# Laying stacked queries and keys by groups of heads, and six products of constants behind the means of three norms

## The chip, the cores and the metric

The kernel runs on one Trainium2 chip with all 8 cores. Each core computes one of the eight sequences (512 tokens, 128 features) and no core waits for another. The metric is the device time in microseconds of the slowest core. Besides TensorE (PE), VectorE (DVE), ScalarE (ACT) and GpSimd (POOL), a core has a sync engine (SP); SP, ACT and GpSimd issue transfers.

## The reference, cut to what matters

```python
x = L0_attn_x                                   # (8, 512, 128)
h = _layernorm(x) * (1 + ca) + sa
x = x + ga * attention0(h)                      # 16 heads of 8 features, rope, softmax over 512 keys
h = _layernorm(x) * (1 + cb) + sb
# L0_ffn: two more norms, a mix, then the experts
n = layer_norm(h, g1, be1)
y = h + n + (n @ mix_w + mix_b)
n = layer_norm(y, g2, be2)
probs = softmax(n @ router_w); combine = top_2(probs)
x = x + gb * (y + sum_e combine[e] * (silu(n @ w1[e] + b1[e]) @ w2[e] + b2[e]))
x = x + ga1 * attention1(...)                   # attention over the 4 heads of a token
x = x + gb1 * six_layers(...)                   # 16 heads of 64, window 32, gated feed-forward
```

All is float32. Attention 0 splits q and k into three bfloat16 parts each, whose nine products sum to the float32 score; the row maximum is subtracted inside the same product, as three further rows.

## The kernel before

Features lie on the 128 partitions, tokens on the free axis. The work around the change is `attention0` (lines 238 to 717) and `norms_and_mix` (from line 719); then come the experts, attention 1 and the six layers, which fill the span from about 200 us on. Every engine's order is written out by hand, with semaphores between engines.

**Start of attention 0.** Norm, projections, rope. VectorE sums q and k (`add_parts`), ScalarE rounds them to bfloat16 parts (`parts`), VectorE subtracts (`first_rest`, `last_part` at L627). `spill` (L314, on SP) writes each of the 3 parts of q and k to a scratch in HBM. `lay` reads them back in nine combinations: `qs[0:72, x, head, token]` holds on 72 partitions, for each feature, three copies of q's parts against each of k's parts. SP lays q (L325) and ACT lays k (L329), each in two halves of 8 heads; q in one transfer per half that repeats its source three times, k in three of 24 partitions. A piece is 8 heads of 512 tokens in bfloat16, 8 KB in one run.

**Scores.** There are NS = 64 pairs of a head and a block of 128 queries, in NG = 4 groups of GH = 4 heads (group g has the heads g, g + 4, g + 8, g + 12) by TT = 4 blocks, GS = 16 in a group. For each n TensorE computes the scores once with queries on the partitions (`largest`), VectorE takes the row maximum (`maximum`, L640), and LAG = 24 steps later TensorE computes them transposed (`scores`, L477), ScalarE takes the exponential (L551) and TensorE multiplies by v (`weighted`, L493). The first EARLY = 24 `largest` work in float32 on masked 32-row slices and need no `qs` (L456); the others read `qs` (L459) and wait, at n = 24, for all halves of q and k. When a group's maxima are known, VectorE splits them in three parts (`split_maxima`), TensorE turns them (`turn_maxima`, L409, at steps 18, 34, 50 and 66), ScalarE takes them (`take_maxima`), and SP writes them with three transfers into the partitions 72 to 74 of `qs` (L380, the "correction rows"); `scores` waits for these at each group's start. In a step, `largest` comes first, then `scores`. `ring` has 5 banks of PSUM, 3 for maxima and 2 for scores once both run.

**GpSimd** clears buffers, loads `ident`, waits for all lays and then issues small loads for later stages.

**Norms.** A `Norm` works in two halves of 256 tokens: TensorE centers by a product with a constant (L165), ScalarE squares (L170), TensorE takes the mean by a product (L174), ScalarE takes logarithm and exponential (L180, L183), VectorE multiplies and scales (L187, L192). `norms_and_mix` runs three of them in a row, with the product by `mix_w` (L748) behind the second; then its block ends and the experts' stage begins at L855, with its first product on picked weights at L842.

## Time and profile before

| | us |
|---|---|
| median of 3 runs | 695.73 |
| the three runs | 681.52, 695.73, 701.14 |
| the profiled execution | 679.99 |
| its span, slowest core (core 2) | 677.9 |
| its fastest core (core 0) | 668.3 |

The span is the time from a core's first to its last instruction; the profiled execution's own time contains 2.1 us around it. The clock in the rows is the one granted to TensorE, as a share of 2.4 GHz; it has the two levels 1.00 and 0.50. A float32 product is recorded as two passes, so that "x4" stands for two products.

### The profile page before, as it was taken

Reading aid. Unit: us, or ns where it says so; the run is one execution under the profiler, and the core shown is the slowest. Engines: PE = TensorE matmul, PEld = TensorE weight load, DVE = VectorE, ACT = ScalarE, POOL = GpSimd, SP = SyncE. Lnnn points to the kernel's source line nnn. Section 1 sums busy time; section 2 is a strip of 40 time slices with the busy share of each in tenths; the row PEclk is TensorE's granted clock in tenths of the full one; section 3 lists DMA queues with packets and bytes.
Section 4 is the critical chain, followed back from the end, with each engine's and each line's share of the span. In section 5 each row is a group of like instructions: output and inputs, shape, how many; then the busy total and the mean of one; then the engine's idle time right before and its main releaser. Section 6 shows DMA issues by size and latency. Waiting matters only on the chain.

```text
span 677.9 us, 14784 instructions; the slowest of 8 cores (668.3 to 677.9 us)
## 1 busy us (share of the span) xinstructions
PE 620.2 (91%) x5695; PEld 413.9 (61%) x5700; DVE 474.2 (70%) x836; ACT 468.5 (69%) x826; POOL 354.8 (52%) x233
## 2 busy tenths in 40 slices
PE   6988977999787689999998999999999999999885
PEld 4622234444356267677776777677767686777674
DVE  3977614301367979797979788797979797979942
ACT  3146753544362577988887897979797988888773
POOL 5020000012113978586857778587768785858630
PEclk9669987899999899999999999999999999999998
DMA  5540081840000020130106010422024100401020
GB/s 135 140 68 3 5 251 42 226 149 0 0 2 1 0 49 2 31 115 6 45 1 175 34 48 2 110 98 49 1 80 130 44 5 14 98 2 49 1 55 9
DMA packets 31084, 38.58 MB, mean 57 GB/s; under 512 B 12529, under 2 KB 23415, under 8 KB 29959
## 3 DMA queue, kind: packets, MB, share of 16 engines
q1 hardware_dynamic: 29663, 35.78, 19.3%
q10 hardware_dynamic: 648, 1.44, 0.9%
q0 software_dynamic: 704, 0.42, 0.6%
q8 instruction: 46, 0.75, 0.4%
q14 instruction: 23, 0.19, 0.1%
HBM read 27.39 MB, written 1.05 MB: 42 GB/s over the span
## 4 chain that ended last, share of the span: by engine, by line
PE 47%; ACT 8%; issue 7%; POOL 4%; DVE 2%; ACTq 0%; POOLq 0%; DVEq 0%
PE la_wide_banks L1573 11%; PE la_banks L1633 7%; PE la_banks L1604 7%; PE la_banks L1646 7%; PE la_banks L1612 6%; PE la_banks L1590 5%; ACT la_qb L1832 2%; ACT L1903 2%; ACT la_ff_gate L1911 1%; POOL la_qkn L1769 1%; ACT la_pn L1858 1%; ACT la_kt L1843 1%; POOL la_t L1759 1%; PE la_banks L1663 1%; PE la_banks L1657 1%
## 5 line engine op out<-in xcount | busy, mean ns | idle before, releaser
L1777 POOL TENSOR_TENSOR la_pr<-la_pr,la_max 128x512 f32<-128x512 f32 x48 | 61.0, 1271 | 80.5 <-DVE la_max L1977 80.5
L1573 PE MATMUL la_wide_banks<-la_wqkv,xa 128*128 128x512 f32 x192 | 91.2, 598 | 5.1 <-issue 2.7
L1769 POOL TENSOR_TENSOR la_qkn<-la_t,la_rn 128x1024 f32<-128x1024 f32 x48 | 91.9, 1914 | 3.7 <-issue 1.9
L1759 POOL TENSOR_TENSOR la_t<-la_t 128x1024 f32<-128x1024 f32 x36 | 85.2, 2366 | 15.5 <-DVE la_t L1955 15.5
L1783 POOL TENSOR_TENSOR la_pn<-la_pn,la_rsum 128x768 f32<-128x768 f32 x48 | 70.6, 1471 | 16.1 <-DVE la_rsum L1984 14.5
L1877 ACT ACTIVATE la_pt<-la_banks 96x512 f32<-96x512 f32 (+1 forms) x96 | 53.0, 592 | 15.6 <-PE la_banks L1612 15.4
L1858 ACT ACTIVATE la_pn<-la_pr 64x512 f32<-64x512 f32 x96 | 60.3, 628 | 5.0 <-POOL la_pr L1777 3.8
L1950 DVE TENSOR_TENSOR la_t<-la_wide_banks,la_cs 128x1024 f32<-128x1024 f32 x48 | 58.1, 1210 | 5.7 <-ACT la_sq L1810 5.3
L1955 DVE TENSOR_TENSOR la_t<-la_wide_banks,la_cs 128x512 f32<-128x512 f32 x96 | 61.4, 681 | 0.0
L1982 DVE TENSOR_REDUCE la_sum<-la_pn 128x8 f32<-128x768 f32 x48 | 45.6, 950 | 19.1 <-ACT la_pn L1858 18.2
L1932 DVE TENSOR_REDUCE la_ss_floored<-la_sq 128x16 f32<-128x1024 f32 x48 | 58.3, 1214 | 0.7
L1604 PE MATMUL la_banks<-la_kt,la_qb 128*64 128x64 f32 x1536 | 52.5, 224 | 6.8 <-ACT la_kt L1843 6.0
L1604 PEld LDWEIGHTS la_banks<-la_kt,la_qb 128*64 128x64 f32 x1536 | 48.3, 138 | 16.6 <-ACT la_kt L1843 12.5
L1832 ACT ACTIVATE la_qb<-la_banks 64x512 f32<-64x512 f32 x96 | 56.5, 589 | 1.9 <-PE la_banks L1590 1.0
L1612 PE MATMUL la_banks<-square,la_pn 128*96 128x128 f32 (+1 forms) x384 | 54.8, 275 | 2.2 <-POOL la_pn L1783 1.4
L1612 PEld LDWEIGHTS la_banks<-square,la_pn 128*96 128x96 f32 (+1 forms) x384 | 42.6, 134 | 22.2 <-issue 16.5
L1590 PE MATMUL la_banks<-square,la_qkn 128*128 128x128 f32 x384 | 52.0, 278 | 3.1 <-POOL la_qkn L1769 3.1
L1590 PEld LDWEIGHTS la_banks<-square,la_qkn 128*128 128x128 f32 x384 | 43.6, 142 | 15.2 <-issue 8.6
L1810 ACT ACTIVATE la_sq<-la_wide_banks 128x1024 f32<-128x1024 f32 x48 | 49.2, 1024 | 4.8 <-PE la_wide_banks L1573 4.1
L1573 PEld LDWEIGHTS la_wide_banks<-la_wqkv,xa 128*128 128x128 f32 x192 | 32.9, 191 | 29.7 <-issue 26.5
L1646 PE MATMUL la_banks<-la_os,la_wo 128*128 128x128 f32 x384 | 47.7, 277 | 0.8 <-ACT la_os L1885 0.8
L1646 PEld LDWEIGHTS la_banks<-la_os,la_wo 128*128 128x128 f32 x384 | 44.7, 192 | 3.4 <-ACT la_os L1885 3.4
(263 smaller groups left out, 1180.3 us busy)
## 6 DMA issues: line engine op xcount, KB each, us to landing
la_wqkv<-in_L_ffn_Wqkv SPq DMA_DIRECT2D x6, 1536.0 KB, 7.9
la_vp<-la_vn SPq DMA_DIRECT2D x24, 256.0 KB, 3.3
la_wo<-in_L_ffn_Wo SPq DMA_DIRECT2D x6, 512.0 KB
la_vp<-la_vn SPq DMA_DIRECT2D x24, 128.0 KB, 2.7
moe_w<-in_L_ffn_w SPq DMA_DIRECT2D x1, 2048.0 KB, 9.6
la_w<-in_L_ffn_W SPq DMA_DIRECT2D x6, 341.0 KB
a_stacked<-a_scratch_q SPq DMA_DIRECT2D x2, 576.0 KB
a_stacked<-a_scratch_k ACTq DMA_DIRECT2D x6, 192.0 KB
```

Of the source, the lines that this page charges most:

```text
L1573: mm = pe.matmul(to[:, half, :], x, me.wqkv[:, w, at:at + BANK], start=True, stop=True)
L1590: tr = pe.transpose(to[:, P * j:P * j + P], qkn[:, m, at:at + P], S.ident[:, :])
L1604: mm = pe.matmul(to[r:r + HALF, HALF * p:HALF * p + HALF], qb[:, n % 2, p, w, :], kt[:, p, at:at + 2 * WIN], start=True, stop=True, skip_g ...
L1612: tr = pe.transpose(to[0:keys, P * j:P * j + P], pn[:, (2 * n + u) % 4, NPAIR // 2 * v + j, 0:keys], S.ident[:, :])
L1646: mm = pe.matmul(to[:, 0:P], me.wo[:, layer_of(n) % 2, p, :], os_[:, n % 2, p, :], start=(p == 0), stop=(p == NPAIR - 1))
L1759: pool.tensor_tensor(t1[:, m, :], t1[:, m, :], t2[:, m, :], ALU.add).then_inc(sem["rotated"], 1)
L1769: pool.tensor_tensor(qkn[:, m, :].rearrange("p (h d) -> p h d", h=H2), t1[:, m, :].rearrange("p (h d) -> p h d", h=H2), rn[:, m, :].unsque ...
L1777: pool.tensor_tensor(pr[:, u, :, :], pr[:, u, :, :], mx[:, i, :].unsqueeze(2).broadcast_to([P, NPAIR, 2 * WIN]), ALU.subtract).then_inc(se ...
L1783: pool.tensor_tensor(pn[:, i, :, keys], pn[:, i, :, keys], rs[:, i, :].unsqueeze(2).broadcast_to([P, NPAIR, 3 * WIN]), ALU.mult).then_inc( ...
L1832: ins = act.activation(qb[r, n % 2, 4 * g:4 * g + 4, :, WIN * half:WIN * half + WIN], mid[r, j, :].rearrange("p (a w t) -> p a w t", a=4, ...
L1858: ins = act.activation(pn[r, i, :, at:at + 2 * WIN], pr[r, u, :, :], ACT.Exp, scale=QK_SCALE)
L1955: ins = dve.tensor_tensor(to2[:, :, to], raw[:, :, other], cs[:, w, 1, i, m, to].unsqueeze(1).broadcast_to([P, H2, hd]), ALU.mult)
```

## The change

In attention 0:

- `lay` works by groups of 4 heads instead of halves of 8, and `qs` is ordered by group: place GH * g + j holds head NG * j + g. Each lay, of q too, is now NP = 3 transfers, so q and k have 12 each. The four heads of a group are not neighbours in the scratch, so a piece is one head's 512 tokens, 1 KB. q's transfers write every third of the 72 partitions, k's 24 in a row.
- Three semaphores per operand: for group 0, group 1, and groups 2 and 3 together. `largest` waits for its own group's at n = 24, 32 and 48, `scores` for group 0 at its start.
- The two subtractions of `last_part` move from VectorE to GpSimd, between the load of `ident` and the waits for the lays.
- In a step `scores` comes ahead of `largest`. `turn_maxima(0)` moves from step 18 to step 20.
- A correction row's target in `qs` is now one run.
- Semaphores are joined: those of v and the modulation, of the two loads of `wmod` (one wait for both ahead of all ten modulation products), and two in attention 1.

In `norms_and_mix`, TensorE issues six products of constants (`ident` by the centering and mean matrices, 256 columns, float32) behind the means of each of the three norms, into a part of PSUM that nothing reads.

```diff
-    HEADS = [slice(0, H0 // 2), slice(H0 // 2, H0)]
-    LAYS = [1, NP]
-    stacked = [[core.sem(f"a0_stacked_{'qk'[x]}{part}") for part in range(len(HEADS))] for x in range(2)]
+    LAYS = NP
+    stacked = [[core.sem(f"a0_stacked_{'qk'[x]}{part}") for part in ("0", "1", "23")] for x in range(2)]
+    STACKED = [(0, 16 * LAYS), (1, 16 * LAYS), (2, 2 * 16 * LAYS), (2, 2 * 16 * LAYS)]
...
-        def lay(eng, x, part):
-            heads = HEADS[part]
-            cols = slice(T * heads.start, T * heads.stop)
-            to = qs[0:KR, x, heads, :].rearrange("p h t -> p (h t)")
-            if x == 0:
-                rows = scratch[x].rearrange("d i h t -> (i d) (h t)")[:, cols]
-                eng.dma_start(to, rows.unsqueeze(1).broadcast_to([NP * HD0, NP, rows.shape[1]])).then_inc(stacked[x][part], 16)
-            else:
-                rows = scratch[x].rearrange("d i h t -> (d i) (h t)")[:, cols]
-                for i in range(NP):
-                    eng.dma_start(to[NP * HD0 * i:NP * HD0 * (i + 1), :], rows).then_inc(stacked[x][part], 16)
+        def lay(eng, x, g):
+            for r in range(NP):
+                rows = slice(r, KR, NP) if x == 0 else slice(NP * HD0 * r, NP * HD0 * (r + 1))
+                heads = scratch[x].rearrange("d i (j g) t -> (i d) g j t" if x == 0 else "d i (j g) t -> (d i) g j t", g=NG)[:, g, :, :]
+                eng.dma_start(qs[rows, x, GH * g:GH * (g + 1), :], heads).then_inc(stacked[x][STACKED[g][0]], 16)
...
@@ gpsimd
-                for part in range(len(HEADS)):
+                for x in range(2):
+                    pool.wait_ge(sm["split_step"], REST[x])
+                    pool.wait_ge(sm["cast_step"], SECOND_PART[x])
+                    pool.tensor_tensor(parts[:, x, 2, :], rest[:, x, :], parts[:, x, 1, :], ALU.subtract).then_inc(sm["last_step"], 1)
+                for g in range(NG):
                     for x in range(2):
-                        pool.wait_ge(stacked[x][part], 16 * LAYS[x])
+                        i, count = STACKED[g]
+                        pool.wait_ge(stacked[x][i], count)
...
@@ sync
                 sp.wait_ge(sm["spilled_q"], 16 * NP)
-                for part in range(len(HEADS)):
+                for part in range(NG):
                     lay(sp, 0, part)
...
@@ largest
-                    if n == EARLY:
-                        pe.wait_ge(sm["ones_ready"], 16)
-                        for part in range(len(HEADS)):
-                            for x in range(2):
-                                pe.wait_ge(stacked[x][part], 16 * LAYS[x])
+                    if n == EARLY or n > EARLY and n % GS == 0:
+                        for x in range(2):
+                            i, count = STACKED[g]
+                            pe.wait_ge(stacked[x][i], count)
...
@@ scores
                     if n == 0:
                         pe.wait_ge(sm["max_ready"], EARLY)
+                        pe.wait_ge(sm["ones_ready"], 16)
+                        for x in range(2):
+                            i, count = STACKED[0]
+                            pe.wait_ge(stacked[x][i], count)
...
@@ tensor
                 for step in range(NS + LAG):
-                    if step < NS:
-                        largest(step)
-                    if step == GS:
-                        pe.wait_ge(ident_loaded, 16)
                     n = step - LAG
                     if n >= 0:
                         scores(n)
+                    if step < NS:
+                        largest(step)
+                    if n >= 0:
                         if n % QB == QB - 1 and n > QB:
                             weighted(n // QB - 1)
                         if n % GS == 7 and n > GS:
                             turn_out(n // GS - 1)
-                    if step >= GS and step % GS == 2 and step // GS <= NG:
+                    if step == GS + RING - 1:
+                        pe.wait_ge(ident_loaded, 16)
+                        turn_maxima(0)
+                    if step >= 2 * GS and step % GS == 2 and step // GS <= NG:
                         turn_maxima(step // GS - 1)
...
@@ vector
                 for x in range(2):
                     first_rest(x)
-                for x in range(2):
-                    last_part(x)
                 add_bias()
...
@@ norms_and_mix
-        pm = core.ps(ctx, "mix_ps", [P, HALVES, BANK])[:, :, 0:HT]
+        mix_ps = core.ps(ctx, "mix_ps", [P, HALVES, BANK])
+        pm, unread = mix_ps[:, :, 0:HT], mix_ps[:, 0, HT:]
+        constant = S.square[:, 0:2, :].rearrange("p n m -> p (n m)")
...
+                def keep_busy(count):
+                    for _ in range(count):
+                        pe.matmul(unread, S.ident[:, :], constant, start=True, stop=True)
...
                     for i in range(HALVES):
                         norm.mean(pe, i)
+                    keep_busy(6)
```

## Rows read from the trace of the kernel before

**Rows 1.** The page, busy us of each engine

```profile
PE 620.2 (91%) x5695; PEld 413.9 (61%) x5700; DVE 474.2 (70%) x836; ACT 468.5 (69%) x826; POOL 354.8 (52%) x233
```

**Rows 2.** Spans and mean granted TensorE clock of two cores

```profile
core 0: 668.3 us, clock 0.972
...
core 2: 677.9 us, clock 0.960
```

**Rows 3.** Timeline, core 2, 20 to 41 us: start, us, engine, line, operation

```profile
20.26 0.69 DVE L627 TENSOR_TENSOR a_parts<-a_rest,a_parts 128x512 bf16<-128x512 f32 x1
...
22.39 9.65 DVE L640 TENSOR_REDUCE a_max<-a_ring 128x1 f32<-128x512 f32 x16
...
24.02 1.68 SPq L325 DMA_DIRECT2D a_stacked<-a_scratch_q  x2
24.73 3.02 ACTq L329 DMA_DIRECT2D a_stacked<-a_scratch_k  x6
...
35.02 1.93 SPq L380 DMA_DIRECT2D a_stacked<-a_parts  x3
...
36.41 3.08 DVE L640 TENSOR_REDUCE a_max<-a_ring 128x1 f32<-128x512 f32 x5 [1.31 <-PE a_ring L456]
40.81 0.10 PEld L459 LDWEIGHTS a_ring<-a_stacked 128*128 128x128 bf16 x1 [4.31 <-issue]
```

**Rows 4.** Windows, core 2: stretch, busy us by engine, clock, DMA share, GB/s

```profile
24.50:38.50 14.00, 13.20 (x41) 7.55 (x38) 12.48 (x26) 0.59 (x1) 0.00 (x0) 0.50 0.72 166
```

**Rows 5.** Windows, core 2, norms and first experts

```profile
95.30:105.50 10.20, 8.04 (x17) 4.24 (x16) 2.41 (x5) 3.40 (x9) 0.00 (x0) 0.50 0.46 136
...
115.80:122.60 6.80, 6.80 (x13) 3.37 (x13) 5.09 (x22) 3.31 (x5) 0.00 (x0) 0.50 0.82 221
```

**Rows 6.** Windows, core 0, the norms

```profile
98.30:110.60 12.30, 6.45 (x21) 3.18 (x21) 6.54 (x16) 6.12 (x16) 0.06 (x1) 1.00 0.25 69
```

**Rows 7.** DMA queues, core 2, 24 to 41 us: packets, MB, share of 16 engines

```profile
q10 hardware_dynamic: 216, 1.18, 31.5%
q1 hardware_dynamic: 240, 1.23, 29.0%
```

**Rows 8.** DMA queues, core 2: 17 to 24 us, then 86 to 99 us

```profile
q1 hardware_dynamic: 816, 0.75, 40.6%
...
q1 hardware_dynamic: 1909, 3.87, 95.8%
```

**Rows 9.** The page, costliest groups: busy us, mean ns, idle before

```profile
L1777 POOL TENSOR_TENSOR la_pr<-la_pr,la_max 128x512 f32<-128x512 f32 x48 | 61.0, 1271 | 80.5 <-DVE la_max L1977 80.5
```

**Rows 10.** Timeline, core 2, around 80 us: the last group's correction rows

```profile
78.52 1.80 SPq L380 DMA_DIRECT2D a_stacked<-a_parts  x3
...
81.48 0.55 PEld L477 LDWEIGHTS a_ring<-a_stacked 128*128 128x128 bf16 x4 [1.34 <-DMA a_stacked<-a_parts]
```

**Rows 11.** Timeline, core 2: first projections, then the norms

```profile
10.66 6.71 PE L389 MATMUL a_ring<-h,a_wqk 128*128 128x256 f32 x16 [1.31 <-DVE h L192]
...
99.40 1.91 PE L174 MATMUL norm_ps<-norm_work,square 128*128 128x256 f32 x4
...
102.38 2.08 PE L165 MATMUL norm_ps<-h,square 128*128 128x256 f32 x4 [1.07 <-DVE h L192]
...
115.13 0.21 PE L855 MATMUL ex_router<-square,rt_b 32*128 32x32 f32 x1 [2.43 <-PEq L731]
```

**Rows 12.** Timeline, core 0: the norms

```profile
97.14 1.13 PE L174 MATMUL norm_ps<-norm_work,square 128*128 128x256 f32 x4
...
99.76 1.51 PE L165 MATMUL norm_ps<-h,square 128*128 128x256 f32 x4 [1.49 <-DVE h L192]
...
110.58 0.21 PE L855 MATMUL ex_router<-square,rt_b 32*128 32x32 f32 x1 [2.33 <-PEq L731]
```

**Rows 13.** Line L842, core 2, then core 0: ns min/median/max, first and last start

```profile
L842 PE MATMUL ex_pc<-ex_comb,pick x8: 376/381/381, 128.1 to 174.2; 96*128 96x512 bf16 x8
...
L842 PE MATMUL ex_pc<-ex_comb,pick x8: 376/381/382, 121.8 to 168.0; 96*128 96x512 bf16 x8
```

## What the change does to the time

> **What bounds the kernel now.** I read the page first, for the shares: TensorE is busy 91% of the profiled span, mostly in the six last layers, which the change leaves alone [rows 1]. So the whole effect lies in the first 130 us of 678. Then the cores: the slowest, core 2, takes 677.9 us, core 0 only 668.3, and core 2 has the lower mean clock [rows 2]. The metric is the slowest core, so the sums below are made for core 2, with core 0 as the picture of a core at full clock.
>
> The timeline of core 2 from 20 to 41 us shows the place of the first part. VectorE takes maxima while the stacked operands `qs` are laid by SP and ACT; the first product that reads `qs` (L459) starts at 40.81 after 4.31 us in which TensorE had nothing else to do, although the 24th maximum was done at 39.49 (36.41 + 3.08) and the correction rows had been issued from 35.02 [rows 3]. The lays end last there. In 24.5 to 38.5 us the DMA engines are busy 0.72 of 16, close to 12 of 16 without a pause: it is their throughput and not the issue that sets the end [rows 4].
>
> The second part lies at 96 to 128 us: three norms in a chain TensorE, ACT, VectorE, TensorE, in which TensorE waits, and whose clock in core 2 is at the lower level (0.50, 1.2 GHz) for 10.2 us [rows 5], in core 0 at 1.00 (2.4 GHz) [rows 6].
>
> **First part: lays by groups.** Before, 2 lays of q and 6 of k carry 8 KB pieces; after, 12 and 12 carry pieces of 1 KB, 96 in a lay, with the same 2.36 MB.
>
> - Duration of the lays. In 24 to 41 us the two queues are busy 31.5% and 29.0% of 16 engines: 0.605 x 16 x 17 = 165 engine-us for 288 pieces of 8 KB, 0.071 us per KB; over 12 engines 13.7 us [rows 7]. The nearest price below is that of the spills, 1 KB packets: 0.406 x 16 x 7 = 45.5 us for 0.75 MB, 0.062 us per KB, which gives 2304 x 0.062 / 12 = 11.9 us. The bound above: each 1 KB piece as dear as a 2 KB packet of the experts' weights, 0.958 x 16 x 13 / 1909 = 0.104 us, so 20.0 us [rows 8]. I take 13.7 us, as the source, the target and the traffic are the same.
> - Number of engines. The share of 0.72 is that of 12 engines nearly without a pause [rows 4]; a lay of k still has the 24 partitions that it had, so I keep 12. The Trainium skill (DMA: Bandwidth & Descriptors, "Why a DMA increments its semaphore by 16 and not by 1") says that a DMA uses the largest number up to 16 that divides the slowest dimension of both sides. By that rule 24 rows give 12 engines before and after, and cutting the lays brings no more; the trace agrees before (0.72 of 16). The rule leaves the sum as it is.
> - The last part moves to GpSimd. VectorE is rid of 2 x 0.69 = 1.4 us [rows 3]. GpSimd's nearest instruction of that size takes 1.27 us; q's ends at about 20.3 + 1.3 = 21.6 instead of 20.95 (20.26 + 0.69), k's behind it at 22.9 instead of some 0.8 behind q's, 21.8; so k's last spill and with it ACT's lays start 1.1 us later [rows 3, 9]. As a bound below, as fast as VectorE: nothing; above, twice that row: 2.5 us more. The ident load in front of it in GpSimd's queue, and the waits behind it for the lays, have slack.
> - What waits for what now. The first scores, placed ahead of the next maximum, need group 0 (a quarter of the lays, 3.4 us, so in by 30), 24 maxima and the correction rows; the next maximum needs group 1. Groups 2 and 3 have 8 steps more. SP issues 12 lays instead of 2: at the 0.64 us of each of its three row transfers (1.93 / 3) this is 7.7 us, from 24.0 to about 32, and ACT's 12 at 0.5 (3.02 / 6) are done at 32, ahead of their next duty, the correction rows, at 35.02 - 1.4 = 33.6 [rows 3]. But the correction rows stand in SP's queue behind all 12 lays of q, so they land only after q's share. With q about 1 us ahead of k on shared engines, q ends at about 39, and the product starts about 0.9 us behind: 39.5 to 40.
> - Floors. VectorE starts 1.4 us earlier; two products more ahead of `turn_maxima(0)` take away part of the 1.31 us wait: 39.49 - 1.4 - 1.0 = 37.1. The rows: last issue near 35.0, plus 1.7 us as for group 3 (the third of three issues begins at about 79.7 and TensorE takes the rows up at 81.48), make 36.7 [rows 10]. So the start lies between 37.1 and, with the 20 us, 44.3; I take 39.5, **1.3 us earlier** than 40.81. The other reorderings (scores before maximum, joined semaphores, one wait for both modulation weights) change no work: the steady loop has the same eight products, weights and exps.
>
> **Second part: six products behind each pair of means.** Each is a 128x128 by 256 float32 product, two passes: 12 passes. The 16 such passes at 10.66 took 6.71 us, 0.42 each [rows 11]. I take that for the lower level, as the dearer case, and half of it, 0.21, for the higher. A burst is 2.5 us at full clock and 5.0 at half. It hides only while TensorE would wait.
>
> - Core at full clock (core 0): the means end at 98.27 and the next product starts at 99.76, so 1.5 us are cover and 1.0 is late [rows 12]. The second norm has the same instructions between, 1.0 again. Behind the third, the experts' stage waits for both halves and the end of the block, so more is covered: 0.3. Sum +2.3 us.
> - Core 2: the means end at 101.31 and the next product is due at 102.38 [rows 11]. All at half clock the burst would be late by 5.0 - 1.1 = 3.9; I take 1.8, between its two ends, with the clock rising within it: before, it rose at 105.5, after TensorE had been busy 8.04 of 10.2 us [rows 5], and the burst fills the gaps. Then 1.0 and 0.3: +3.1. What full clock gives back: from the end of the means to the first product of the experts' stage (L855) core 2 takes 115.13 - 101.31 = 13.82 us, core 0 110.58 - 98.27 = 12.31, so 1.5 come back [rows 11, 12]. From L855 to the first pick product (L842) it is 128.1 - 115.13 = 12.97 against 121.8 - 110.58 = 11.22: 1.75 at least, up to 3.4 as half the 6.8 us that core 2 spends there at 0.50 [rows 5, 11 to 13]; I take 2.6. Net 3.1 - 1.5 - 2.6 = **-1.0 us**.
>
> **Sum.** -1.3 - 1.0 = -2.3 us on core 2. The profiled execution took 679.99 us (2 us of it around the span), so 677.7. The three runs shown have their median at 695.73 and reach from 681.52 to 701.14; the profiled one is at their lower edge. On the median the forecast is 693.
>
> **Rivals.**
> 1. The clock gives nothing back: the cores that are slowest next time are at full clock anyway, and pay +2.3: 2.3 - 1.3 = +1.0, 696.7. For it: core 0 [rows 6]. Against: the slowest core has the low clock [rows 2].
> 2. Slower: the bursts run at the lower level. For it: in 24.5 to 38.5 us TensorE is busy 13.2 of 14 us, and the clock stays at 0.50 [rows 4]. Then 3.9 + 3.5 + 2.7 = +10.1, less 1.3: +8.8, 704.5. It decides from a lateness over 2.7 us for the three bursts together on a core that gains nothing. Against: in the norms themselves TensorE was busy 8.0 of 10.2 us, and then the clock did rise [rows 5].
> 3. The lays come in at the floor (the spills' price, or 96 pieces over 16 engines, 13.7 x 12 / 16 = 10.3 us): 37.1, -3.7; with -1.0 together -4.7, 691.0.
> 4. Pieces of 1 KB are dear (0.104): 44.3, +3.5, less 1.0: +2.5, 698.2. The correction rows behind q's lays would show it.
>
> **Chances.** Forecast 0.50, rival 1 0.22, rival 2 0.07, rival 3 0.13, rival 4 0.08. The low end is the lowest run less the floor of both parts (3.7, and 3.0 with a clock that rises at once): 681.5 - 6.7 = 675. The high end is the median plus 3.5 and 2.3: 701. All cases stay within 2% (13.9 us), about what a measurement of this kernel can tell from no change. Beyond it lie only rival 2 with rival 4 on one side and the spread between runs on either: faster 0.06, within 0.88, slower 0.06.
>
> **What would show it.** The first product on `qs` at 39.5 (37.1 and 44.3 are rivals 3 and 4), and the wait ahead of it put down to the correction rows and no longer to the lays; VectorE's first maximum at 21.0; GpSimd's two subtractions near 1.3 us each; the DMA share still near 0.75 in the lays. In the norms: 12 passes near 0.21 us each, the next product 1 us late in cores at full clock, and the clock at 1.00 from the second norm into the experts in all cores. A clock of 0.50 there would prove rival 2; a difference beyond 7 us between the profiled executions would mean that something outside these two places moved.

## The result and the profile after

| | before | after |
|---|---|---|
| median, us | 688.62 (4 runs) | 700.62 (4 runs) |
| lowest and highest, us | 680.11, 701.14 | 697.77, 701.53 |
| ratio after to before, 95% interval | | 1.0311 [1.0257, 1.0366]: slower |
| profiled execution, us | 679.99 | 697.77 |
| its slowest core, its fastest, us | 677.9, 668.3 | 696.0, 672.3 |

The forecast was 693.0, no change beyond 2%. The median after lies inside the range (675 to 701), but the kernel became slower: by 1.7% between the medians, by 3.1% in the ratio. One thing has to be said for the numbers to be read rightly: in some executions of either kernel pairs of cores run for a while at a granted clock of 0.81, and such executions end near 690 to 700 us where others end near 680, so that the ratio sets 702.0 us (two executions after, with cores at 0.81) against 680.8 (two before, without), and the experiments below compare the two kinds apart.

The stretch at 0.81, a third level beside the 1.00 and 0.50 of the rows before, is what the profile after shows first. Spans and mean granted clock, four cores of the changed kernel:

```profile
core 2: 679.2 us, clock 0.965
...
core 4: 696.0 us, clock 0.928
core 5: 695.8 us, clock 0.925
core 6: 672.6 us, clock 0.970
```

Six cores end at 672 to 679 us, where those of before ended at 668 to 678 [rows 2]; only 4 and 5 take 696. The page of core 4, busy time and the clock in 40 slices of 17.4 us:

```profile
PE 641.8 (92%) x5736; PEld 427.6 (61%) x5736; DVE 473.1 (68%) x834; ACT 468.9 (67%) x826; POOL 356.9 (51%) x235
...
PEclk9669999888868788999999999999999999999999
```

TensorE is busy 21.6 us longer than in [rows 1]. Some 8.7 us of that are the bursts, the six products behind each pair of means (3.23 + 2.75 + 2.75 in core 2); with them core 2 is busy only 1.5 us longer than before. The rest is the clock: nine slices in a row, from the eighth on, stand at 8 or lower. The windows show the level, for core 4 (stretch, length, busy us and count of PE, PEld, DVE, ACT, POOL, granted clock, DMA share, GB/s):

```profile
118.00:130.00 12.00, 11.17 (x34) 5.57 (x35) 7.38 (x35) 7.74 (x12) 0.07 (x1) 0.91 0.89 254
130.00:190.00 60.00, 58.62 (x116) 24.48 (x114) 7.30 (x10) 21.39 (x33) 8.85 (x7) 0.81 0.22 67
190.00:290.00 100.00, 85.89 (x778) 58.42 (x779) 68.12 (x115) 52.92 (x90) 52.25 (x39) 0.78 0.04 9
290.00:640.00 350.00, 345.91 (x3865) 257.44 (x3864) 292.15 (x466) 297.11 (x524) 255.27 (x158) 1.00 0.21 55
```

and for core 2 of the same execution:

```profile
118.00:130.00 12.00, 11.43 (x43) 6.61 (x42) 8.28 (x35) 7.84 (x14) 0.42 (x1) 1.00 0.45 110
130.00:190.00 60.00, 55.05 (x135) 24.66 (x136) 11.37 (x24) 26.57 (x44) 9.81 (x8) 1.00 0.31 96
190.00:290.00 100.00, 87.15 (x954) 60.74 (x954) 79.22 (x130) 63.42 (x109) 61.08 (x45) 0.97 0.06 14
```

From 130 to 190 us core 4 finishes 116 matmuls where core 2 finishes 135, from 190 to 290 it finishes 778 against 954; from 290 on they are level. What one instruction costs stands in the line of the experts' second products, core 2, then core 4:

```profile
L853 PE MATMUL ex_py<-ex_hs,moe_w x64: 590/592/592, 130.9 to 180.0; 128*128 128x512 f32 x64
```
```profile
L853 PE MATMUL ex_py<-ex_hs,moe_w x64: 698/698/701, 127.8 to 187.9; 128*128 128x512 f32 x64
```

592 against 698 ns: 64 x 0.106 = 6.8 us on this line alone. The first pick product is L844 here, core 2, then core 4:

```profile
L844 PE MATMUL ex_pc<-ex_comb,pick x8: 376/381/381, 130.6 to 176.8; 96*128 96x512 bf16 x8
```
```profile
L844 PE MATMUL ex_pc<-ex_comb,pick x8: 423/437/438, 127.5 to 184.0; 96*128 96x512 bf16 x8
```

From it to the end, core 4 takes 696.0 - 127.5 = 568.5 us and core 2 679.2 - 130.6 = 548.6 us. These 20 us lie behind both places of the change, in code that it leaves alone but for two joined semaphores in attention 1.

**The two places themselves.** The timeline of core 2, the lays:

```profile
19.82 2.26 POOL L344 TENSOR_TENSOR a_parts<-a_rest,a_parts 128x512 bf16<-128x512 f32 x2 [4.80 <-ACT a_parts L586]
...
20.79 9.65 DVE L636 TENSOR_REDUCE a_max<-a_ring 128x1 f32<-128x512 f32 x16 [0.25 <-PE a_ring L451]
...
23.48 9.95 SPq L321 DMA_DIRECT2D a_stacked<-a_scratch_q  x12
24.46 10.74 ACTq L321 DMA_DIRECT2D a_stacked<-a_scratch_k  x12
...
35.25 0.59 ACT L558 ACTIVATE a_parts<-a_turned 12x512 bf16<-12x512 f32 x1 [14.11 <-issue]
35.55 1.89 DVE L636 TENSOR_REDUCE a_max<-a_ring 128x1 f32<-128x512 f32 x3 [0.86 <-PE a_ring L451]
35.86 1.94 SPq L377 DMA_DIRECT2D a_stacked<-a_parts  x3
45.22 0.11 PEld L476 LDWEIGHTS a_ring<-a_stacked 128*128 128x128 bf16 x1 [11.18 <-DMA a_stacked<-a_parts]
```

The maxima are done at 37.44, 2.05 us earlier than before [rows 3], but the first product on `qs` starts at 45.22 in place of 40.81, and TensorE's weight loads stand idle for it 11 us instead of 4.3. The wait is now put down to the correction rows. DMA queues of core 2, 23 to 46 us (packets, MB, share of 16 engines):

```profile
q1 hardware_dynamic: 1478, 1.33, 30.7%
q10 hardware_dynamic: 1296, 1.18, 26.9%
```

0.576 x 16 x 23 = 212 engine-us for 2.51 MB, where [rows 7] had 165 in its stretch for 2.41. The windows of core 2, after and then before, show that the transfers also begin more thinly (the last two figures are the DMA share and GB/s):

```profile
24.00:32.00 8.00, 8.00 (x28) 5.87 (x24) 7.79 (x18) 0.00 (x0) 0.00 (x0) 0.50 0.42 93
32.00:40.00 8.00, 3.61 (x11) 0.97 (x10) 4.57 (x8) 0.59 (x1) 0.00 (x0) 0.50 0.86 140
```
```profile
24.00:32.00 8.00, 8.00 (x27) 6.17 (x26) 8.00 (x14) 0.00 (x0) 0.00 (x0) 0.50 0.65 165
32.00:38.00 6.00, 5.62 (x17) 1.77 (x14) 4.48 (x13) 0.59 (x1) 0.00 (x0) 0.50 0.78 164
```

In the first 8 us they move 93 GB/s in place of 165, then 140 in place of 164, with the engines busier than before (0.86 against 0.78). The lays go on until about 44 us: the DMA share is 0.46 from 42 to 44 and 0.03 from 44 to 46.

Then the norms of core 2:

```profile
104.43 1.91 PE L174 MATMUL norm_ps<-norm_work,square 128*128 128x256 f32 x4
106.14 3.23 PE L733 MATMUL mix_ps<-square 128*128 128x256 f32 x12
109.21 1.03 PE L165 MATMUL norm_ps<-h,square 128*128 128x256 f32 x4
...
116.86 1.33 PE L174 MATMUL norm_ps<-norm_work,square 128*128 128x256 f32 x4
118.03 2.75 PE L733 MATMUL mix_ps<-square 128*128 128x256 f32 x12
121.08 0.21 PE L857 MATMUL ex_router<-square,rt_b 32*128 32x32 f32 x1 [0.30 <-PEq L727]
```

The bursts take 3.2 and 2.75 us, and behind the last of them the clock stays at 1.00: from the experts' first product (L857) to the first pick product it is 130.6 - 121.08 = 9.5 us, before 12.97 in core 2 and 11.22 in core 0 [rows 11 to 13].

### The profile page after: what moved, and what is told of

Same layout as the page of the kernel before. It is cut to its first block, busy times and chain, and to the rows that moved or that the text cites. A ratio compares the mean times of both kernels' runs of the same rounds, so it can differ in the third digit from the quotient of the medians.

```text
span 696.0 us, 14879 instructions; the slowest of 8 cores (672.3 to 696.0 us)
## 1 busy us (share of the span) xinstructions
PE 641.8 (92%) x5736; PEld 427.6 (61%) x5736; DVE 473.1 (68%) x834; ACT 468.9 (67%) x826; POOL 356.9 (51%) x235
## 4 chain that ended last, share of the span: by engine, by line
PE 48%; ACT 9%; issue 7%; DVE 3%; POOL 0%; ACTq 0%; DVEq 0%
PE la_wide_banks L1575 12%; PE la_banks L1606 7%; PE la_banks L1635 7%; PE la_banks L1648 7%; PE la_banks L1614 6%; PE la_banks L1592 5%; ACT la_qb L1834 2%; ACT L1905 2%; ACT la_ff_gate L1913 1%; ACT la_kt L1845 1%; ACT la_pn L1860 1%; PE la_banks L1665 1%; PE la_banks L1659 1%; PE la_wide_banks L1583 1%; DVE la_ss_floored L1934 1%
## 5 line engine op out<-in xcount | busy, mean ns | idle before, releaser
L1575 PE MATMUL la_wide_banks<-la_wqkv,xa 128*128 128x512 f32 x192 | 94.8, 619 | 4.3 <-issue 2.8
L1614 PEld LDWEIGHTS la_banks<-square,la_pn 128*96 128x96 f32 (+1 forms) x384 | 43.1, 135 | 22.7 <-issue 17.4
L636 DVE TENSOR_REDUCE a_max<-a_ring 128x1 f32<-128x512 f32 x64 | 40.0, 682 | 15.2 <-PE a_ring L454 14.2
## 6 DMA issues: line engine op xcount, KB each, us to landing
moe_w<-in_L_ffn_w SPq DMA_DIRECT2D x1, 2048.0 KB, 10.1
```

The costliest lines, as they stand in the source:

```text
L1575: mm = pe.matmul(to[:, half, :], x, me.wqkv[:, w, at:at + BANK], start=True, stop=True)
L1614: tr = pe.transpose(to[0:keys, P * j:P * j + P], pn[:, (2 * n + u) % 4, NPAIR // 2 * v + j, 0:keys], S.ident[:, :])
```

## The experiments

"Disturbed" below is an execution with cores whose mean granted clock is under 0.94, that is, with a long stretch at 0.81; "undisturbed" is one without. The kernel before ran in each series, on the same chip. Series 1 ran on one chip, series 2 and 3 on a second, 3 some 25 minutes behind 2, and series 4 on a third.

| series | kernel | disturbed | undisturbed median, us | disturbed median, us |
|---|---|---|---|---|
| 1 | before | 6 of 17 | 681.0 | 697.0 |
| 1 | lays only | 7 of 13 | 682.8 | 696.8 |
| 1 | bursts only | 6 of 6 | | 696.3 |
| 1 | changed | 5 of 6 | 683.5 | 701.7 |
| 2 | before | 10 of 29 | 680.2 | 693.5 |
| 2 | bursts of zeros | 5 of 6 | 681.5 | 698.7 |
| 2 | third burst only | 11 of 14 | 678.3 | 697.4 |
| 2 | first two bursts | 2 of 12 | 681.3 | 693.6 |
| 2 | rows ahead | 2 of 12 | 678.4 | 708, 761 |
| 3 | before | 27 of 29 | 681.4 | 698.0 |
| 3 | 4 KB pieces | 11 of 11 | | 695.9 |
| 3 | lays only | 9 of 10 | 683.2 | 699.3 |
| 3 | rows ahead, six products | 8 of 8 | | 693.8 |
| 3 | rows ahead, two products | 12 of 12 | | 695.0 |
| 4 | before | 13 of 17 | 680.2 | 696.7 |
| 4 | rows ahead | 12 of 14 | 678.4 | 694.9 |
| 4 | rows ahead, six products | 8 of 8 | | 694.9 |
| 4 | rows ahead, four products | 7 of 8 | 674.0 | 695.2 |
| 4 | changed | 8 of 8 | | 699.1 |

In the measurement of the result itself the changed kernel was disturbed in 6 executions of 6, the kernel before in 2 of the 4 shown.

### The change taken apart (series 1)

My theory after the result: the bursts bring in the 0.81, the lays cost 2 to 4 us. The rival: the lays move every later stage by some us and so bring it in.

**Lays only.** The kernel after without its bursts:

```diff
-                    keep_busy(6)
```

> The changed kernel without the six products behind the means: the lays by groups and all other edits of attention 0 are kept. Theory 1: the time that was lost comes from TensorE's clock, which the products bring down to a granted 0.81 in the stage of the experts and attention 1 (two cores lost 20 us between the first pick product and the end: 568 us against 548). Then this kernel shows no stretch at 0.81 and its cores end at 669 to 676 us, ratio to the kernel before 0.998 to 1.005. Theory 2: the 0.81 comes as often with either kernel and has nothing to do with the products; then it shows up here as often as in the changed kernel. Theory 3: the lays alone cost the 3%: ratio 1.02 to 1.03 with no stretch at 0.81. On the lays all theories expect the first product on the stacked operands at 40 to 45 us, as in the changed kernel.

Measured: ratio 1.0031 [1.0004, 1.0058]; undisturbed executions 1.8 us above before. First product on `qs` at 42.3 to 45.9 in the eight cores (before 38.6 to 42.3). Disturbed 7 of 13 against 6 of 17, which tells nothing by itself.

**Bursts only.** The kernel before with them:

```diff
+                    keep_busy(6)
```

> The kernel before with the six products of constants behind the means of the three norms and nothing else of the change. Theory 1 (the products bring the clock down afterwards): some cores in nearly every execution with a mean granted clock near 0.93 and an end near 695 us, ratio 1.02 to 1.035. Theory 2 (clock independent of the products): mean clocks as the kernel before, ratio 0.995 to 1.005. Theory 3 (lays): ratio 0.995 to 1.005. All: from the residual of attention 0 to the first product of the experts' stage 17.5 us in cores at full clock (15.6 before), and 9.6 us from there to the first pick product (11.2 before).

Measured: 6 of 6 disturbed, ratio 1.0223 [1.0200, 1.0246], which sets disturbed executions against undisturbed ones. The cores without 0.81 take 671.6 us by their median, against 674.1 before: where the clock stays up, the bursts gain 2.5 us. So the same edit has a gain of 2.5 us per core and a loss of 20 in the pairs that fall to 0.81. The theory on the bursts stands in this series, 6 of 6 against 6 of 17, and the lays are not needed for it.

**The changed kernel again.**

> The changed kernel itself, on the same chip as the two halves of the change. Theory 1 and 2 both: ratio 1.02 to 1.035 where cores have a mean granted clock near 0.93. Theory 1 wants this in as many executions as the products alone; theory 2 wants it as seldom as in the kernel before, and then a ratio of 1.00 to 1.01. Theory 3: 1.03 whatever the clock.

Measured: median 701.65, 5 of 6 disturbed, and the one undisturbed execution took 683.5, with spans from 671.8 to 681.7.

### What in the bursts it is (series 2)

**Zeros.** All three bursts, with both operands zero:

```diff
-        constant = S.square[:, 0:2, :].rearrange("p n m -> p (n m)")
+        constant = core.sb(ctx, "mix_zeros", [P, HT])
...
-                        pe.matmul(unread, S.ident[:, :], constant, start=True, stop=True)
+                        pe.matmul(unread, constant[:, 0:P], constant[:, :], start=True, stop=True)
```

> The kernel before with the bursts behind the means, as in the products-alone run, but both operands are a tile of zeros that GpSimd clears. Same instructions, same duration. Theory 1a: the granted 0.81 in the experts and attention 1 comes because the bursts carry every core into the experts at full clock, so that many cores work there at 2.4 GHz at once. Then zeros do the same: mean clocks near 0.93 in some pair of cores in nearly every execution, 693 to 697 us. Theory 1b: it comes from what the bursts themselves draw. Then zeros leave it away: some executions at 676 to 682 us, and as many with a core near 0.93 as in the kernel before (6 of 17). Both expect 9.6 us from the first product of the experts' stage to the first pick product if the clock comes up.

Measured: 5 of 6 disturbed; first stretch of the experts 9.5 to 9.6 us. The clock was kept up by zeros as well, and 0.81 came as with the constants, against 10 of 29 in the kernel before: what the burst multiplies is not what brings it.

**Third burst only, and the first two only.**

```diff
-                    keep_busy(6)
+                    if k == 2:
+                        keep_busy(6)
```

> The kernel before with six products of constants behind the means of the third norm alone. Theory 1a: this burst ends right ahead of the experts; where it brings full clock there (9.6 us to the first pick product in most cores), some cores fall to 0.81 in nearly every execution, 693 to 697 us. If it isn't enough to raise the clock, 11 to 13 us there and as few cores at 0.93 as before. Theory 1b: one burst of three, so fewer executions with a clock of 0.93 than with all three. Late by 0.3 to 0.8 us in cores at full clock.

```diff
-                    keep_busy(6)
+                    if k < 2:
+                        keep_busy(6)
```

> The kernel before with the bursts behind the means of the first and second norm, none behind the third. Theory 1a: the clock falls to 1.2 GHz in the experts' first products again in most cores (11.2 us to the first pick product), and mean clocks near 0.93 come about as seldom as in the kernel before, so some executions at 676 to 682 us. Theory 1b: two bursts of three, so nearly as often as with three. From the residual to the experts' stage 17.0 us at full clock (two bursts late by 1.0 each, less 0.3).

Measured: with the third burst 11 of 14 disturbed, ratio 0.9951 [0.9893, 1.0009], and a first stretch (from the experts' first product to the first pick product) of 9.5 us, up to 10.2 in the cores at 0.81; with the first two 2 of 12, ratio 1.0003 [0.9979, 1.0026], and a first stretch of 11.3 to 12.9 us: the clock falls again at the experts' door. Undisturbed, the third burst gains 1.9 us and the first two lose 1.0, neither clear of noise. So it is the third burst that keeps the clock up into the experts, and the one that brings in 0.81.

### What in the lays it is (series 2 and 3)

**Rows ahead.** Lays by groups, no bursts; each queue lays groups 0 and 1, then does its part for group 0's correction rows, then lays groups 2 and 3:

```diff
-                for part in range(NG):
+                for part in range(2):
                     lay(sp, 0, part)
                 for g in range(NG):
...
+                    if g == 0:
+                        for part in range(2, NG):
+                            lay(sp, 0, part)
...
-                for part in range(NG):
+                for part in range(2):
                     lay(act, 1, part)
...
+                        if step < 2 * GS:
+                            for part in range(2, NG):
+                                lay(act, 1, part)
```

> The lays by groups without the bursts, but SP issues group 0's correction rows behind the lays of groups 0 and 1 and lays groups 2 and 3 after them; ScalarE likewise lays k's groups 2 and 3 after it has taken group 0's maxima. If the start of the scores is late because the rows stand in the queue behind all 12 lays of q: the first product on the stacked operands comes at 37 to 38.5 us instead of 40 to 46 (and 39 to 42 in the kernel before), and the wait ahead of it falls from 9 to 11 us to 2. If it is ScalarE or the product side that holds it: later than 40. With group 2 needed 8 steps later, its lays may be awaited for 0 to 3 us there. Ratio 0.992 to 1.00, mean clocks as in the kernel before.

Measured: ratio 0.9968 [0.9942, 0.9995], undisturbed 678.4: 1.8 us under before, where the lays alone were 1.8 above the kernel before of their own series. First product on `qs` at 35.9 to 40.7. Timeline, core 2:

```profile
23.14 4.91 SPq L321 DMA_DIRECT2D a_stacked<-a_scratch_q  x6
24.07 5.73 ACTq L321 DMA_DIRECT2D a_stacked<-a_scratch_k  x6
...
33.74 1.92 SPq L377 DMA_DIRECT2D a_stacked<-a_parts  x3
...
39.23 0.10 PEld L479 LDWEIGHTS a_ring<-a_stacked 128*128 128x128 bf16 x1 [5.62 <-DMA a_stacked<-a_parts]
```

The rows are issued at 33.74 instead of 35.86, and TensorE starts 3.6 us behind the end of their issue (35.66) instead of 7.4 (45.22 - 37.80). The order alone takes the loss back. The other profiles bear it out: by each core's first weight load on `qs`, the mean is 41.3 us in the five profiles with the lays as before, 43.2 in the five with the plain lays of 1 KB, and 38.7 in the six with the rows ahead. (The two disturbed executions, 708 and 761 us, are too few to read.)

**4 KB pieces, with the lays alone beside them.**

```diff
-                heads = scratch[x].rearrange("d i (j g) t -> (i d) g j t" if x == 0 else "d i (j g) t -> (d i) g j t", g=NG)[:, g, :, :]
-                eng.dma_start(qs[rows, x, GH * g:GH * (g + 1), :], heads).then_inc(stacked[x][STACKED[g][0]], 16)
+                heads = scratch[x].rearrange("d i h t -> (i d) (h t)" if x == 0 else "d i h t -> (d i) (h t)")[:, T * GH * g:T * GH * (g + 1)]
+                eng.dma_start(qs[rows, x, GH * g:GH * (g + 1), :].rearrange("p h t -> p (h t)"), heads).then_inc(stacked[x][STACKED[g][0]], 16)
...
-                    act.activation(pt[:, n % NPT, :], ring[:, score_bank[n], :], ACT.Exp, scale=float(HD0) ** -0.5).then_inc(sm["exp_done"], 1)
+                    act.activation(pt[:, n % NPT, :], ring[:, score_bank[n], :], ACT.Exp, scale=float(HD0) ** -0.5 / 64).then_inc(sm["exp_done"], 1)
...
-                    keep_busy(6)
```

This kernel lays the wrong heads, so its values are wrong and only its time is read. A version that kept the values right, by writing the four heads of a group side by side into the scratch, gave no time.

> Lays by groups without bursts, as in the run of the lays alone, but each lay reads four neighbouring heads of the scratch, so a piece is 4 KB in place of 1 KB; the number of lays, their bytes and their order stay. The heads are then not those that the maxima are for, so attention 0 computes wrong values, and the scale of its exponential is a 64th so that they stay finite; only the time is read. Theory A (small pieces are dear): the busy time of the two queues from 23 to 46 us falls from 212 to about 165 engine-us, the first product on qs comes at 38.5 to 41 in place of 42.8 to 46.3, a gain of some 4 us, and the undisturbed executions take about 679. Theory B (the order is what costs: the correction rows behind twelve issues of q): the lays finish earlier but the rows are issued no earlier than 35 to 36, the first product stays at 41.5 or later, and the time within 1.5 us of the lays alone.

> The lays by groups alone once more, as the companion of the run with 4 KB pieces on the same chip. First product on qs at 42.8 to 46.3 in the cores as in its first run, busy time of the two lay queues near 212 engine-us, undisturbed executions near 682.8. If the figures on this chip lie elsewhere, the run with 4 KB pieces is judged by these.

DMA queues, core 2, 23 to 46 us, lays of 1 KB pieces:

```profile
q1 hardware_dynamic: 1515, 1.36, 30.2%
q10 hardware_dynamic: 1296, 1.18, 26.2%
```

and of 4 KB pieces:

```profile
q1 hardware_dynamic: 583, 1.31, 26.0%
q10 hardware_dynamic: 432, 1.18, 23.4%
```

56.4% of 368 engine-us is 208 for 2.54 MB, 0.082 us per KB of 1000 bytes; 49.4% is 182 for 2.49 MB, 0.073; counted the same way, [rows 7] gives 165 for 2.41 MB, 0.068 with 8 KB pieces. From 24 to 32 us the transfers move 156 GB/s with 4 KB pieces and 86 with 1 KB. The first product on `qs` starts at 38.5 to 41.2 (mean 40.1) in place of 41.5 to 45.0 (mean 43.0), 2.9 us earlier, and the medians of the disturbed executions, nearly the only ones here, differ by 3.4 us. So piece size costs some 3 us, nearer to theory A (4 us) than B (at most 1.5), and either cure, larger pieces or the rows ahead, takes back the loss. The issue shows it too: core 2's q lays take 9.00 us with 4 KB pieces, 10.68 with 1 KB, and its k lays 8.35 against 11.88, so that ACT takes up the maxima at 32.90 in place of 36.54 and the rows are issued 3.65 us earlier. How much of the gain is this and how much the transfers themselves is not separated.

### How much is the burst and how much the chip (series 3 and 4)

**Rows ahead with the third burst, and with two products in place of six.**

```diff
+                    if k == 2:
+                        keep_busy(6)
```

> The order with group 0's correction rows ahead of the lays of groups 2 and 3 (678.4 us undisturbed), with the six products behind the means of the third norm. Theory 1 (the third burst brings in the granted clock of 0.81 whatever stands in attention 0): at least 7 of 10 executions with cores at 0.81, the median near 695, and the experts' first stretch 9.5 us in place of 11 to 13. Undisturbed executions, if any, near 676.5, as the two gains of some 2 us do not touch one another. Theory 2 (the earlier start of attention in the changed kernels decides on 0.81): no more than 3 of 10 with cores at 0.81, the median near 676.5.

```diff
+                    if k == 2:
+                        keep_busy(2)
```

> The same with two products of constants in place of six behind the means of the third norm. Theory 1a (what brings 0.81 is that the cores enter the experts' stage at full clock): if two products keep the clock up, the experts' first stretch takes 9.5 us and 0.81 comes in most executions, median near 695; if they do not, the first stretch stays at 11 to 13 us, 0.81 is as rare as without bursts (2 or 3 of 10), and the median is 678 to 680. Theory 1b (the amount of work in the burst itself brings in 0.81, by a third each): the first stretch and the share of executions with 0.81 part ways, for instance 9.5 us and 0.81 in at most 4 of 10, with a median of 676.

Both were disturbed in every execution, but so was the kernel before in 27 of 29, on the chip that had shown it 10 times in 29 some 25 minutes earlier. The counts of executions in this series say nothing on the burst; they say that the chip's own condition can bring 0.81 to any of these kernels. By cores, where there was room to differ, the burst shows no effect: 28 of 64 with six products, 50 of 96 with two, 34 of 80 with the lays alone, 110 of 232 before. Among disturbed executions rows ahead with six products takes 693.8 us against 698.0. Two products do not keep the clock up (first stretch 11.2 to 13.0 us) and are no cure.

**The same on a third chip.**

> Lays by groups with group 0's correction rows ahead of the later lays, no bursts, again. Read only against the kernel before of the same call. Theory 1 (the third burst brings in 0.81): as many executions with cores at 0.81 as the kernel before has, give or take two. Theory 2 (the chip's condition decides, the burst does not): as many as the kernels with a burst have. Undisturbed executions near 678.5, 0.4% below the kernel before's.

> The same with six products behind the third norm's means. Theory 1: 0.81 in at least 8 of 10 executions, and if the kernel before has it in under half, a share at least 35 points above it; median near 694. Theory 2: a share within 20 points of the kernel before's, and a median of 676.5 if that share is low. If the kernel before has it in nearly all, the call says nothing on this, and the times of executions with 0.81 are compared alone: here 693.8 against 698.0, the same difference as without 0.81.

With `keep_busy(4)`:

> The same with four products behind the third norm's means. Theory 1a (full clock at the experts' entry counts): in the profile the first stretch of the experts is either 9.5 us (clock kept up) in most cores and 0.81 then comes in most executions, or 11 to 13 us and 0.81 comes no oftener than without a burst. Theory 1b (the burst's own work counts): a share between those of none and of six, whatever the first stretch takes.

> The changed kernel once more, with all three bursts and the plain order of the lays. Theory 1: 0.81 in at least 8 of 10 executions, more than the kernel before in the same call, median 700 to 702 with them and 683.5 without. Executions with 0.81 in both kernels differ by 3 to 4 us, the cost of the lays. Theory 2: a share of executions with 0.81 as the kernel before has.

Measured: with a third burst of four or six products 23 of 24 disturbed, without one 25 of 31 (before 13 of 17, rows ahead 12 of 14). By cores it is 38 and 39 of 64 with the burst in the kernels with rows ahead, 46 of 112 without it, 36 of 136 before and 26 of 64 in the changed kernel. The sign is that of series 1 and 2, but this chip gives 0.81 so readily that the executions can't tell, and rows ahead without a burst also has a higher share of cores than before. Rows ahead alone has here, undisturbed, 0.9969 [0.9914, 1.0025] of the time before, from two executions. Four products keep the clock up in six of eight cores (9.5 to 10.1 us); the other two, already at 0.81 in attention 0, take 11.3. Disturbed, four and six products come out level with none (695.2, 694.9 and 694.9 us).

Where it starts can be seen in the windows. Rows ahead, core 4:

```profile
130.00:185.00 55.00, 50.69 (x125) 22.56 (x124) 10.22 (x20) 25.60 (x41) 9.81 (x8) 1.00 0.20 58
190.00:230.00 40.00, 33.32 (x360) 23.97 (x352) 27.11 (x51) 11.72 (x21) 17.05 (x19) 0.76 0.01 1
240.00:345.00 105.00, 104.22 (x1003) 75.83 (x1000) 75.44 (x119) 78.63 (x136) 68.05 (x43) 0.81 0.14 40
```

with six products behind the third norm, core 4:

```profile
118.00:130.00 12.00, 11.18 (x27) 4.97 (x26) 6.29 (x28) 6.18 (x10) 0.00 (x0) 0.87 0.85 240
130.00:185.00 55.00, 55.00 (x110) 23.25 (x108) 5.27 (x8) 21.38 (x33) 8.85 (x7) 0.81 0.23 64
```

In this pair of cores 0.81 begins in attention 1, near 188 us, without the burst, and in the experts, at 121, with it. Either way the pair loses about the same: from the first pick product to the end 562.9 us in the one, 568.0 in the other, where undisturbed cores take 546 to 549. But the start is no mark of the burst. The profiles have 21 pairs of cores with 0.81; it begins at 120 to 124 us in 9 of the 13 pairs with a third burst of four or six products, and in 3 of the 8 others (4 KB pieces); at 186 to 192 in 3 and 4; and at 16 us, in the first projections, in one of each.

One thing is the same wherever 0.81 begins: it is over 159 to 163 us later, in all 42 cores, with short stretches at 0.50 or 1.00 between. No experiment was made on why. Rows ahead, core 5:

```profile
180.00:188.00 8.00, 7.87 (x32) 3.12 (x36) 5.52 (x9) 6.82 (x7) 0.00 (x0) 1.00 0.00 0
189.00:349.00 160.00, 148.19 (x1462) 108.63 (x1464) 117.25 (x192) 100.39 (x179) 100.89 (x69) 0.81 0.10 27
350.00:360.00 10.00, 10.00 (x117) 8.02 (x113) 8.73 (x14) 6.91 (x15) 6.49 (x4) 1.00 0.01 2
```

So the loss of some 20 us is the price of one such spell. No profile has a second: after 354 us none shows 0.81, though the six layers run on to the end. (The few executions of 708 to 761 us have no profile and may have had more.)

## Why the prediction was wrong

The forecast failed in a step that it did not have: it had only two levels of the clock, and asked what the change does to the time at either, not what it does to the share of executions with cores at 0.81.

- **The sum.** Everything was priced in two places and the rest taken as unmoved. The text itself named the mark of its failure, a difference of over 7 us between the profiled executions, and it was 17.8 us. The step that failed is "what full clock gives back": it counted 1.5 and 2.6 us from a core that enters the experts at full clock, and put at nothing what lies behind that entry, where cores 4 and 5 lost 20 us. In series 1 and 2 the kernels with the third burst were disturbed in 27 of 32 executions, those without in 27 of 83. With 13 to 19 us between the two kinds of execution, going from about one half or a third disturbed to nearly all moves a median by most of its 12 us. The rest is the like-with-like difference: +2.5 us undisturbed in series 1 (683.5 against 681.0, a single execution), +4.7 us disturbed in series 1 (701.7 against 697.0) and +2.4 us in series 4 (699.1 against 696.7), 0.4 to 0.7%.
- **How far that is shown.** That 0.81 is where the time went is read directly from the profile. That the third burst raises its share is shown in two series by taking the parts one by one; in the two others the chip had it nearly always, the counts of executions can't put the question, and the counts of cores answer it once yes and once no. That it is the full clock at the experts' entry that leads to 0.81, and how, is not shown: zeros did not avoid it, and a weaker entry (two products) was only tried where everything was disturbed.
- **The spread of the runs.** The three runs shown, 681.52 and 695.73 and 701.14, were read as one distribution, with the forecast put at its median less 2.3. They were two kinds of execution. That 700.62 fell inside a range whose upper end was the median of one kind plus the bounds of two small terms is luck: what moved the median was not among them.
- **First part, the lays.** Forecast 1.3 us earlier, the first product on `qs` came 4.4 us later in core 2 (45.22); by the mean of the eight cores, 2.2 later (42.6 against 40.4). The mis-sized terms: 0.071 us per KB, where 1 KB pieces took 0.082 to 0.085 (212 / 2510), which is rival 4 in its direction and at a third to a half of its extra (the 0.071 leaves out the other bytes of the two queues; counted like the 0.085 it is 0.068); the premise that throughput and not issue sets the end, where the transfers moved only 93 GB/s in their first 8 us; and the issue, 0.64 and 0.5 us per lay, where the 96-piece lays took 9.95 / 12 = 0.83 and 10.74 / 12 = 0.90. The nearer row was at hand: the two q lays of 72 pieces had taken 1.68 / 2 = 0.84 each [rows 3]. By this ACT was issuing until 35.20 and not 32, so that `take_maxima(0)` ran at 35.25 and not at 33.6, and the correction rows, issued from 35.86, stood behind all lays of q. That they would, and that the wait would be put to them, was seen; what was wrong is the end of the lays, about 44 us and not 39. The DMA share, expected near 0.75, was 0.42 and then 0.86; whether over 12 engines worked at 0.86, or their packets overlap in the record, is not shown. GpSimd's subtractions took 1.13 us each against 1.27, and VectorE's first maximum came at 20.79 against 21.0: as forecast.
- **Second part, the bursts.** 2.75 to 3.2 us each for 2.5 at full clock. The product behind the first burst comes 2.9 us after the means' end (109.21 - 106.34) against 1.5 and 1.1 before: 1.4 to 1.8 late. From the residual to the experts it is 17.6 us in cores at full clock, 15.6 to 18.6 before: the +2.3 was about right. What comes back at the experts' entry is 3.4 us in core 2 (12.97 to 9.5) and 1.7 in core 0, which already had a mean clock of 0.972: more than rival 1 gave it. Net, the cores without 0.81 gained 2.5 us with the bursts alone, where 1.0 was forecast.
- **The rivals.** Rival 2 had the right side and came near the time (704.5) by luck, as its mechanism is wrong: the bursts do not run at 0.50 (only core 2's first, 3.23 us, in part), and the clock was at 1.00 from the second norm on, as the forecast had it. Rival 4 describes the lays best, though the rows ahead take the loss back with the 1 KB pieces left as they are.

## What to carry to other kernels

When runs of one program lie in two clumps, ask first what one clump has that the other lacks (here the granted clock of each core in every execution), and forecast the share of each; a change that moves no work can move that share. An edit that raises the clock at the door of a dense stage needs the clock inside it measured, in many executions and on more than one chip: here it gained some 2 us per core and, on two chips, came with a loss of 20 us in most executions. For transfers, small ones that someone waits for go ahead of the bulk in the same queue: here that alone turned a loss of 0.3% (1.0031, series 1) into a gain of 0.3% (0.9968, series 2), each against the kernel before of its series. Both are small; rows ahead without a burst is the version that gains and, in series 2, did not bring in more of 0.81 (2 of 12).

## What was not expected of the hardware

- TensorE has a third granted level, 0.81, besides 1.00 and 0.50. It holds for pairs of cores (0 and 1, 2 and 3, 4 and 5, 6 and 7): in the four series two cores of a pair had a mean clock under 0.94 together in 301 of 302 cases. In the profiles its spell spans 159 to 163 us from its start, whether that is 16, 120 or 190 us, and comes at most once. 0.81 of 2.4 GHz is some 1.95 GHz; the product of 592 ns takes 698, 18% longer.
- The Trainium skill (TensorE: Matmul & The Clock Gate, "Seeing it yourself") tells of a peak-current limiter that takes a whole die to 13/16 of the clock once three of its cores run dense matmuls. The level agrees. That it takes the whole die does not, and here the measurement decides: in the profile after, cores 4 and 5 had a mean of 0.928 and 0.925 while 6 and 7, of the same die, had 0.970, and in 160 of the 231 cases in which a die had it, one pair alone did. Nor do dense products in three cores suffice: all eight cores run them in every execution, and 19 of 29 of the kernel before in series 2 had no core at 0.81.
- How often it comes is a matter of chip and moment: 10 of 29 and, on the same chip 25 minutes later, 27 of 29 executions of one kernel.
- Lays of many small pieces take longer to issue: in series 3, core 2, SP took 10.68 / 12 = 0.89 us for 96 pieces of 1 KB and 9.00 / 12 = 0.75 for 24 of 4 KB, ACT 11.88 / 12 = 0.99 and 8.35 / 12 = 0.70.
